# Cross-attention on 1 core: query masking by operand rows and a 78th key instead of products with a flag

**Profile.** One profiled execution on the slowest core, in us unless ns is written; L12 is line 12 of the kernel. 1 busy time (PEld: TensorE's weight loads), 2 busy tenths in 40 slices (PEclk: granted clock), 3 DMA queues, 4 the chain that ended last, 5 costly groups with the idle time before them and its releaser, 6 DMA issues.

```text
span 183.7 us, 3517 instructions
## 1 busy us (share of the span) xinstructions
PE 161.0 (88%) x1224; PEld 87.4 (48%) x1224; DVE 137.4 (75%) x305; ACT 100.6 (55%) x134; POOL 102.4 (56%) x125
## 2 busy tenths in 40 slices
PE   7697978889599999999999999999899799799830
PEld 7454634443244456445644564456266265154520
DVE  1769756594956669788978897889979985758991
ACT  3224155564264645666756675666758558886300
POOL 7001760341842471349597959764964675895693
PEclk9999999999978999999999999999999999999995
DMA  5949937768858955864586756465632015001205
GB/s 175 371 129 171 261 82 229 195 151 243 182 152 266 306 148 148 250 201 120 148 264 206 215 160 178 141 203 162 179 128 105 4 68 166 0 39 75 118 0 228
DMA packets 21829, 30.17 MB, mean 164 GB/s; under 512 B 3436, under 2 KB 17356, under 8 KB 21812
## 3 DMA queue, kind: packets, MB, share of 16 engines
q1 hardware_dynamic: 20692, 28.19, 53.6%
q10 hardware_dynamic: 1120, 1.76, 2.8%
HBM read 11.28 MB, written 4.19 MB: 84 GB/s over the span
## 4 chain that ended last, share of the span: by engine, by line
PE 57%; DVE 11%; DMA 9%; issue 7%; POOL 7%; ACT 6%; SPq 1%; POOLq 0%; ACTq 0%; DVEq 0%
PE pv_ps L904 13%; PE work_ps L843 11%; PE work_ps L914 11%; PE scores_ps L895 9%; PE max_ps L864 8%; DMA R<-neg_max_t 4%; DVE neg_max L648 4%; DMA x_t<-in_x_cols 4%; DVE ctx_q L656 2%; PE scores_ps L843 2%; DMA R<-q 2%; POOL y L379 2%; ACT probs L538 2%; POOL y L385 1%; DVE first_max L648 1%
## 5 line engine op out<-in xcount | busy, mean ns | idle before, releaser
L538 ACT ACTIVATE probs<-scores_ps 77x1024 f32<-77x1024 f32 x60 | 60.6, 1018 | 45.9 <-PE scores_ps L895 40.6
L648 DVE TENSOR_REDUCE neg_max<-max_ps 128x6 f16<-128x462 f32 (+1 forms) x84 | 45.6, 566 | 14.4 <-PE max_ps L864 14.3
L864 PEld LDWEIGHTS max_ps<-kb,R 125*128 125x128 f16 x512 | 26.6, 99 | 34.8 <-DVE neg_max L648 17.8
L351 POOL TENSOR_TENSOR q<-q 128x512 f16<-128x512 f32 x14 | 16.2, 1156 | 45.5 <-ACT q L499 45.5
L895 PE MATMUL scores_ps<-R,kb 126*77 126x512 f16 x120 | 36.5, 388 | 2.0 <-DMA R<-neg_max_t 2.0
L864 PE MATMUL max_ps<-kb,R 125*128 125x77 f16 x512 | 32.4, 201 | 4.2 <-DVE neg_max L648 3.3
L904 PE MATMUL pv_ps<-probs,v_all 77*32 77x512 f32 x248 | 33.0, 604 | 2.6 <-ACT probs L538 1.5
L358 POOL TENSOR_TENSOR ctx_n<-ctx_q,rden 128x256 f32<-128x256 f32 x31 | 19.5, 628 | 24.3 <-DVE rden L658 24.1
L656 DVE STREAM_TRANSPOSE ctx_q<-pv_ps 128x512 f32<-128x512 f32 x31 | 22.0, 711 | 9.8 <-PE pv_ps L904 9.4
L914 PE MATMUL work_ps<-wo_t,ctx_e 128*128 128x256 f32 x112 | 27.0, 384 | 0.1
L843 PE MATMUL work_ps<-x_t,wq_t 128*128 128x512 f32 x48 | 24.2, 628 | 0.4
(11 more groups left out here) (90 smaller groups left out, 156.0 us busy)
## 6 DMA issues: line engine op xcount, KB each, us to landing
R<-mask_t SPq DMA_DIRECT2D x12, 616.0 KB
R<-q SPq DMA_DIRECT2D x48, 128.0 KB
x_t<-in_x_cols SPq DMA_DIRECT2D x8, 512.0 KB, 6.0
y<-in_x SPq DMA_DIRECT2D x8, 512.0 KB, 4.5
out<-y SPq DMA_DIRECT2D x7, 512.0 KB, 2.6
mask_i<-in_mask_cols SPq DMA_DIRECT2D x8, 154.0 KB
out<-y ACTq DMA_DIRECT2D x2, 256.0 KB, 2.0
kb<-k SPq DMA_DIRECT2D x12, 38.5 KB, 2.8
```

The lines of the kernel that those rows point to most:

```text
L351: nc.gpsimd.tensor_tensor(q16[:, e, 1, :], q32[:, e, :], q16[:, e, 0, :], ALU.subtract).then_inc(q_low, 1)
L538: nc.scalar.activation(probs[:, s, :, :], scores_ps[scores_buffer(PAIRS * n + s)[0]][0:KEYS, :, :], ACT.Exp).then_inc(exp_done, 1)
L648: nc.vector.tensor_reduce(to[:, t, lo:hi], max_ps[u % 2][:, 0:(hi - lo) * KEYS].rearrange("p (h k) -> p h k", k=KEYS), AX.X, ALU.max, nega ...
L864: last = nc.tensor.matmul(max_ps[u % 2][:, (h - lo) * KEYS:(h - lo + 1) * KEYS], R[m % R_RING][0:MAX_ROW, h, t * P:(t + 1) * P], kb[0:MAX_ ...
```

**Old kernel.**

- time, median of 2: 183.83 us
- profiled execution: 185.51 us, span 183.7 us, mean granted clock 0.978
- TensorE (PE): 161.0 us busy, 88%
- VectorE (DVE): 137.4 us, 75%
- ScalarE (ACT): 100.6 us, 55%
- GpSimd (POOL): 102.4 us, 56%
- DMA: 30.17 MB, 164 GB/s

**Task.**

```python
q, k, v = heads(x, W_Q), heads(ctx, W_K), heads(ctx, W_V)
scores = einsum('bhqd,bhkd->bhqk', q, k) / sqrt(16)
scores = where(mask[:, None] == 1, -1e9, scores)
p = softmax(scores, -1)
out = einsum('bsd,ed->bse', concat(p @ v), W_O) + x
return layernorm(out) * gamma + beta
```

**Change tried.**

`R` and `kb` get two more rows, 128 in all. The row `FULL_ROW` of `R` holds 32768 for a fully masked query and 0 otherwise; in `kb` it is 32768 for the 77 keys, which cancels the mask's part of the score. A 78th key column has context equal to the mean of the 77 (set behind the keys' projection), hence the mean value in `v_all`. `BACK_ROW` holds the same flag, against -32768 for the 77 keys and 1 for the 78th in `kb`, and the exponential's bias is -32768 for the 78th row alone: a fully masked query attends to the 78th key only, any other never to it. The flag is now one row of ReLU(32768 x count - 76 x 32768), which is 32768 or 0, written into `R` by two DMAs a block; three DMAs write the last rows of `kb` once, and the first units of maxima wait for them. `q_scale` and `mask_product` are gone: ScalarE takes the high part of the queries straight out of PSUM, VectorE the low part (which was GpSimd's from the second block on), and the bank is free only behind both. `q_hi` now stands ahead of `exp` in its step. The mask comparisons of blocks 5, 6 and 7 move from GpSimd to VectorE. GpSimd's `norm` comes earlier in its order.

```diff
-MAX_ROW = Q_ROW + 3 * DK
+FULL_ROW = Q_ROW + 3 * DK; MAX_ROW = FULL_ROW + 1; BACK_ROW = MAX_ROW + 1
@@ sync
+            def load_full(m):
+                free_R(m, HALVES - 1)
+                sp.wait_ge(full_ready, m + 1)
+                for row in (FULL_ROW, BACK_ROW):
+                    sp.dma_start(R[m % R_RING][row:row + 1, :, :],
+                                 full_t[m % 2][:, :].unsqueeze(1).to_broadcast([1, HEADS, BLOCK])).then_inc(s_full[m % R_RING], 16)
...
+            load_last_row(0)
             load_k(0, 0)
             load_k(0, 1)
+            load_full(0)
             load_q(0, 0)
             load_q(0, 1)
+            load_last_row(1)
+            load_last_row(2)
...
                 if 1 <= n and n + 2 < N:
                     load_mask(n + 2, 1)
+                    load_full(n + 2)
                     load_q(n + 2, 1)
@@ gpsimd
-                if n + 3 < N:
-                    mask_product(n + 3)
+                norm(n, 0)
                 if n >= 3:
                     plus_beta(n - 3, 0)
-                if n + 3 < N:
-                    q_lo(n + 3, 0)
-                norm(n, 0)
+                norm(n, 1)
...
@@ scalar
-                nc.scalar.activation(not_full[m % 2][:, :], work_ps[:, :], ACT.Sign, bias=all_keys[:, :], scale=-1.0
+                nc.scalar.activation(full_t[m % 2][:, :], work_ps[0:1, :], ACT.Relu, bias=all_but_one[0:1, :]).then_inc(full_ready, 1)
...
-                act.wait_ge(q_scaled, HALVES * m + e + 1)
+                act.wait_ge(q_done, HALVES * m + e + 1)
                 if m > 0:
                     act.wait_ge(s_R[(m - 1) % R_RING][e], loaded_R(m - 1))
-                nc.scalar.activation(q16[:, e, 0, :], q32[:, e, :], ACT.Copy).then_inc(q_high, 1)
+                nc.scalar.activation(q16[:, e, 0, :], bank, ACT.Copy).then_inc(q_high, 1)
...
+                    if n >= 1 and n + 3 < N and s in (2, 4):
+                        q_hi(n + 3, s // 2 - 1, work_ps[:, :])
                     exp(n, s)
...
-                        if s == 2:
-                            q_hi(n + 3, 0)
-                        if s == 4:
-                            q_hi(n + 3, 1)
@@ vector
-                nc.vector.tensor_tensor(q32[:, e, :], bank, not_full[m % 2][:, :], ALU.mult).then_inc(q_scaled, 1)
+                nc.vector.tensor_tensor(q16[:, e, 1, :], bank, q16[:, e, 0, :], ALU.subtract).then_inc(q_low, 1)
...
+            def eq_late(m):
+                dve.wait_ge(s_mask[m % 2], 16 * (m // 2 + 1))
+                dve.wait_ge(count_done, m - 1)
+                for e in range(HALVES):
+                    dve.wait_ge(s_R[(m - 2) % R_RING][e], loaded_R(m - 2))
+                nc.vector.tensor_scalar(eq16[m % 2][:, :], mask_i[m % 2][:, :], 1.0, BIG, ALU.is_equal, ALU.mult
+                                        ).then_inc(eq_ready, 1)
...
                     for m, u in before:
                         reduce_max(m, u)
+                    if n >= 1 and n + 3 < N and s in (2, 4):
+                        q_lo(n + 3, s // 2 - 1, work_ps[:, :])
@@ tensor
+                    if g == 0:
+                        pe.wait_ge(s_full[m % R_RING], 32 * (m // R_RING + 1))
...
             pe.wait_ge(tail_mask, 2)
+            pe.wait_ge(s_last_rows, 48)
             pe.wait_ge(k_low, HALVES)
             max_unit(0, 0)
```

More of the change, by code:

```diff
@@ L30 @@
 CHUNKS = BLOCK // 32
+COLS = KEYS + 1
 Q_ROW = KEYS
-MAX_ROW = Q_ROW + 3 * DK
-ROWS = MAX_ROW + 1
+FULL_ROW = Q_ROW + 3 * DK
+MAX_ROW = FULL_ROW + 1
+BACK_ROW = MAX_ROW + 1
+ROWS = BACK_ROW + 1
 BIG = 32768.0
@@ L52 @@
 NM_FIRST = 5
-PAIR_KEYS = 2 * KEYS
+PAIR_KEYS = 2 * COLS
 LOADS_R = 4
@@ L121, in cross_attention @@
         wq_t, wk_t, wv_t, wo_t = (sb(f"w{c}_t", [P, HALVES, D]) for c in "qkvo")
-        ctx_t = sb("ctx_t", [P, HALVES, BATCH * KEYS])
+        ctx_t = sb("ctx_t", [P, HALVES, BATCH * COLS])
+        ctx_tb = ctx_t[:, :, :].rearrange("p t (b k) -> p t b k", k=COLS)
+        ctx_sum = sb("ctx_sum", [P, HALVES, BATCH])
         gamma_sb = sb("gamma_sb", [P, D])
@@ L130, in cross_attention @@
         minus_half = sb("minus_half", [P, TILES])
-        all_keys = sb("all_keys", [P, 1])
-        k16 = sb("k16", [P, 2, HALVES, BATCH * KEYS], F16)
-        kb_flat = sb("kb", [ROWS, HEADS * BATCH * KEYS], F16)
+        all_but_one = sb("all_but_one", [P, 1])
+        exp_bias = sb("exp_bias", [P, 1])
+        zero32 = sb("zero32", [P, 1])
+        last_rows = sb("last_rows", [1, 3, COLS], F16)
+        k16 = sb("k16", [P, 2, HALVES, BATCH * COLS], F16)
+        kb_flat = sb("kb", [ROWS, HEADS * BATCH * COLS], F16)
         kb_rows = kb_flat[:, :].rearrange("p (h c) -> p h c", h=HEADS)
         kb = kb_flat[:, :].rearrange("p (h b k) -> p h b k", h=HEADS, b=BATCH)
-        v_all = sb("v_all", [KEYS, BATCH, HEADS, 32])
+        v_all = sb("v_all", [COLS, BATCH, HEADS, 32])
         eq16 = [sb(f"eq16_{i}", [KEYS, BLOCK], F16) for i in range(2)]
-        not_full = [sb(f"not_full{i}", [P, BLOCK], F16) for i in range(2)]
-        mask_t = [sb(f"mask_t{i}", [KEYS, BLOCK], F16) for i in range(2)]
-        q32 = sb("q32", [P, HALVES, BLOCK])
+        full_t = [sb(f"full_t{i}", [1, BLOCK], F16) for i in range(2)]
         q16 = sb("q16", [P, HALVES, 2, BLOCK], F16)
@@ L193, in cross_attention @@
         v_zero, v_done, v_ready = sem("v_zero"), sem("v_done"), sem("v_ready")
-        eq_ready, count_done, nf_ready, mask_ready = sem("eq_ready"), sem("count_done"), sem("nf_ready"), sem("mask_ready")
-        q_done, q_scaled, q_high, q_low = sem("q_done"), sem("q_scaled"), sem("q_high"), sem("q_low")
+        eq_ready, count_done, full_ready = sem("eq_ready"), sem("count_done"), sem("full_ready")
+        s_full = [sem(f"s_full{i}") for i in range(R_RING)]
+        q_done, q_high, q_low = sem("q_done"), sem("q_high"), sem("q_low")
         s_R = [[sem(f"s_R{i}_{e}") for e in range(HALVES)] for i in range(R_RING)]
@@ L214, in q_rows @@
         def q_rows(of, part, lo, hi):
-            return of[Q_ROW + part:MAX_ROW:PARTS, lo:hi, :]
+            return of[Q_ROW + part:FULL_ROW:PARTS, lo:hi, :]
         x_rows = x.rearrange("b (m p t) d -> p (b m) t d", p=P, t=TILES)
@@ L292, in _ @@
             load_xt(2)
+            load_full(1)
             load_q(1, 0)
@@ L299, in _ @@
                 load_mask(2, e)
+            load_full(2)
             for e in range(HALVES):
@@ L334, in eq @@
                 pool.wait_ge(count_done, m - 1)
-                pool.wait_ge(mask_ready, m - 1)
+                if m - 2 < SPREAD:
+                    pool.wait_ge(first_mask, HALVES * (m - 1))
                 nc.gpsimd.tensor_scalar(eq16[m % 2][:, :], mask_i[m % 2][:, :], 1.0, BIG, ALU.is_equal, ALU.mult
                                         ).then_inc(eq_ready, 1)
[L339 to L351, removed]
             def norm(m, t):
@@ L393, in _ @@
                                base=0, pattern=[[-1, P]], channel_multiplier=1).then_inc(consts, 1)
-            pool.wait_ge(consts, 4)
+            pool.memset(zero32[:, :], 0.0).then_inc(consts, 1)
+            pool.wait_ge(consts, 5)
             pool.memset(v_all[:, :, :, :], 0.0).then_inc(v_zero, 1)
+            pool.affine_select(out=exp_bias[:, :], in_=zero32[:, :], compare_op=ALU.not_equal, fill=-BIG,
+                               base=-KEYS, pattern=[[0, 1]], channel_multiplier=1).then_inc(consts, 1)
             pool.wait_ge(v_zero, 1)
@@ L453, in _ @@
             times_gamma(N - 5, 1)
+            norm(N - 2, 0)
             plus_beta(N - 5, 0)
-            norm(N - 2, 0)
             plus_beta(N - 5, 1)
+            norm(N - 2, 1)
             moments(N - 4)
-            norm(N - 2, 1)
             times_gamma(N - 4, 0)
@@ L486, in _, with full, q_hi @@
         def _(act):
-            def nf(m):
+            def full(m):
                 act.wait_ge(count_done, m + 1)
                 if m >= 2:
-                    act.wait_ge(q_scaled, HALVES * (m - 1))
-                    act.wait_ge(mask_ready, m - 1)
-                nc.scalar.activation(not_full[m % 2][:, :], work_ps[:, :], ACT.Sign, bias=all_keys[:, :], scale=-1.0
-                                     ).then_inc(nf_ready, 1)
-            def q_hi(m, e):
-                act.wait_ge(q_scaled, HALVES * m + e + 1)
+                    act.wait_ge(s_full[(m - 2) % R_RING], 32 * ((m - 2) // R_RING + 1))
+                nc.scalar.activation(full_t[m % 2][:, :], work_ps[0:1, :], ACT.Relu, bias=all_but_one[0:1, :]).then_inc(full_ready, 1)
+            def q_hi(m, e, bank):
+                act.wait_ge(q_done, HALVES * m + e + 1)
                 if m > 0:
                     act.wait_ge(s_R[(m - 1) % R_RING][e], loaded_R(m - 1))
-                nc.scalar.activation(q16[:, e, 0, :], q32[:, e, :], ACT.Copy).then_inc(q_high, 1)
+                nc.scalar.activation(q16[:, e, 0, :], bank, ACT.Copy).then_inc(q_high, 1)
             def k_hi(e):
@@ L554, in _ @@
```

(93 more changed lines are left out.)

85 lines of the change are left out of this document (38 added, 47 removed).

**Outcome.** Change in run time: +3.6%.

The kernel takes 191.69 us (189.07 to 193.47, 11 runs) against 184.2 us for the kernel before in the same runs (183.2 to 188.29, 10 runs); the ratio is 1.036, with a 95% interval of 1.031 to 1.041. It is slower, where 181.2 us was forecast. Medians here are of all executions and ratios of the undisturbed ones alone, so a ratio need not be the quotient of the medians beside it.

The account below looks back on a forecast made before the run. The prediction took TensorE to bound the middle blocks, with movable time mostly before 51 us. It summed -0.4 (flag), -0.2 (start), -1.5 (first block) and -0.5 (last blocks) to -2.6, so 181.2 us, range 177.5 to 186.0.

Parts of the forecast that it names:

- GpSimd's earlier normalisation may save 0.5 us in the last blocks.: Last blocks: GpSimd normalising earlier in its order was to save perhaps 0.5 us.
- The three last rows of the keys must have landed before the first unit of maxima: Start: two more issues of about 0.6 us each behind the last query transfer were to cost 1.2 us.
- The multiplication by the flag goes from in front of the first query transfer: Start: removing VectorE's multiplication ahead of the first query transfer was to save 0.7 us.
- It goes from in front of the maxima before the first scores too: Start: the multiplication removed ahead of the maxima before the first scores was to save another 0.7 us.
- the net 0.2 us to be gained in the start: Start: two savings of 0.7 us against 1.2 us for the keys' last rows, about -0.2 us net.
- The backlog of transfers is drained earlier: First block: splitting queries earlier lets the synchronising engine issue loads sooner, draining the backlog about 1.5 us earlier.
- In the middle blocks TensorE sets the pace: Middle blocks: TensorE is busy 18.08 of 18.30 us, so most of the removed work was to save nothing there.
- The flag shrinks from 128 rows to one: ScalarE's flag, between count and projection: about 0.1 us less in each of four blocks, 0.4 in all.
- The way to the slower side: Four blocks: ScalarE's wait for loads or the busy bank holds TensorE 1.5 us each, 188 us; slower by over 2%: 0.17.

**Why the prediction was wrong.**

The forecast was 181.2 us, 1.6% below the kernel before (0.2 us from the start, 1.5 from the first block, 0.4 from the flag, 0.5 from the last blocks); the kernel takes 191.69 us, ratio 1.036 (1.031 to 1.041). The main cause is one reordering of GpSimd's list in the seventh block, two points of the 3.6: with that order put back the changed kernel took 187.84 us, ratio 1.016 (1.008 to 1.024), and with that order alone the kernel before took 189.09 us, ratio 1.016 (1.006 to 1.026). The second is a wait in the start, about one point: with the last rows of the keys issued early the changed kernel took 189.64 us, ratio 1.026 (1.018 to 1.035), an interval that overlaps that of the whole change, so that this point rests on the stages: the first scores came 3.3 us sooner. With both undone the ratio is 1.012 (1.005 to 1.019).

- **"GpSimd's earlier normalisation may save 0.5 us in the last blocks."** This is the step that failed. Two normalisations were moved forward, one ahead of an addition that was ready and one ahead of the moments, and both had to wait for VectorE, so that an engine with 61% of its time free did nothing while a result it could have made was wanted. The shift made of the moments came 2.7 us late against the rest, and ScalarE waited 1.24 us for it in front of the exponentials of the last block. TensorE was busy 1.71 us of 4.10 and then ran 5.7 us at a granted clock of 0.51. From the first to the last scores of the last block it took 16.85 us for 12.79, and 13.07 with the order put back. The forecast had no row for its 0.5 us, and did not ask for each moved piece what it waits for and who waits behind it.
- **The three last rows of the keys must have landed before the first unit of maxima, two issues of 0.6 us more, 1.2 in all.** The wait was seen, and its size was not. From the start of its issue the last row took 3.83 us to land, though it is 9.8 KB, and the first unit of maxima moved from 17.00 to 20.58 us, 3.6 us for the 1.2. Issued at 3 us, the rows are no longer waited for, and the unit starts at 17.49. The issues count, and the landing counts more. The Trainium skill, in "DMA: Bandwidth & Descriptors", section "Anatomy of one DMA", fits a DMA issued from GpSimd with a fixed 2.0 us and the bytes over 436 GB/s. This one, issued from the synchronising engine behind transfers of queries, took 3.83 us by the trace, more than that.
- **The multiplication by the flag goes from in front of the first query transfer, 0.7 us less.** The first high part began 0.6 us sooner (10.5 us for 11.1), but two transfers of the flag (1.23 us of issuing) now stand ahead of the queries in the same queue: their issue began at 12.13 us, for 11.77 before.
- **It goes from in front of the maxima before the first scores too, 0.7 us less.** Nothing of it came. The subtraction takes its place there: one takes 687 ns, for 685 of the multiplication. With both parts undone it took 9.70 us from the first unit of maxima to the first scores, for 9.14 before, both at a clock of 1.00. So of the net 0.2 us to be gained in the start nothing came, and the first scores stood 4.3 us later.
- **The backlog of transfers is drained earlier, 1.5 us less in the first block.** The transfer of the maximum row, 6.90 us on the chain of waits, did go from it. But TensorE had stood only 2.03 us for it, and in its place it stands 1.59 us for VectorE, which stands 3.55 us for ScalarE. The first block takes 24.47 us for 24.77. The second block is 1.58 us shorter, at a clock of 1.00 for 0.92, so that about the forecast sum came back, by luck and not by the mechanism named; the changed kernel has its own spell at the low clock in the start (0.94).
- **In the middle blocks TensorE sets the pace.** Right: from the third to the eighth block both take 84.26 us.
- **The flag shrinks from 128 rows to one, 0.1 us in each of four blocks.** Wrong: it takes 678 ns for 683, and those blocks gained nothing.
- **The way to the slower side** was ScalarE waiting for loads, or the busy bank, 1.5 us in four blocks, to 188 us (on the 181.2 forecast it makes 187.2). In the middle blocks nothing of it shows: a block takes 18.28 us for 18.29. The loss came by another way.
- Not foreseen: the bias as an operand makes an exponential 92 ns longer (1107 ns with it, 1015 without), 5.5 us of ScalarE in the 60 of them counted. Without it the kernel took 191.47 us, ratio 1.035 for 1.036, so it costs nothing that these runs can measure. The Trainium skill ("ScalarE: Activation LUTs", section "What ACT_TABLE_LOAD costs") has each per-partition pointer operand add about 93 ns. These runs agree, with their 92.

Open: the rest of 0.7 to 1.2%. In the run with both undone the start is 1.5 us longer (the first unit of maxima begins at 17.96 us for 17.00, and 0.6 us more go before the first scores), the first two blocks together are 0.3 us shorter, and the last block is 0.3 us longer. No run puts the flag's transfers behind the queries, so whether they are the cause in the start is not shown. Taking the queries' high part one step sooner lowered VectorE's stand from 3.55 to 1.94 us, but the time (1.007 for 1.012) does not resolve what it is worth.

**What to carry to other kernels.**

On an engine with a fixed order, work put earlier is not free because the engine is idle: what stands behind it waits for its inputs too, so move a piece only ahead of pieces that wait for something later, and look for who waits for the ones passed over. A new semaphore in front of the first large stage should be costed by the transfer's landing, not its issue, and a transfer of constants belongs where the queue is idle. When two losses are undone one at a time and together, compare stage by stage as well as in total, for a spell at the low clock can move from one stage to the next and hide what was gained.

**What the runs showed of the hardware.**

- In the kernel after a shortage of work cost twice. TensorE was busy 1.71 us of 4.10, and its granted clock was 0.51 for the next 5.7 us. The kernel before with the new order of GpSimd alone had 0.65 over 7.0 us there. The kernel before, and the kernel after with the order put back, had 1.00 in that place; but the run that takes the queries' high part one step sooner had 0.59 and 0.56 for 4 us there, with the order put back as well, so that the new order is not the only way into it. The Trainium skill ("TensorE: Matmul & The Clock Gate", section "Part 1: The HAM clock gate") has two levels, 1.2 and 2.4 GHz. The stretch at 0.51 agrees with the lower.
- A spell at the low clock in the first 75 us was in each of these profiled executions, and only its place differed: the second block before (0.92), the start after (0.94), the first block with the rows issued early or both undone (0.93). Not every execution can have one: seven of the kernel before had a mean granted clock of 0.992 to 0.995 and spans of 181.2 to 182.6 us, for 0.978 and 183.7 in the profiled one.
- ScalarE took 678 ns for 1 row of 512 (a ReLU) and 683 ns for 128 rows of 512 (a sign), both out of PSUM and with a bias from a tile.
- A transfer of 9.8 KB into one row took 3.83 us from the start of its issue to its landing, behind transfers of queries, and 7.1 us when the three of them were issued together at 3 us, beside the first loads.
